# First feed-forward: its last eight weight tiles taken by token halves, with the first half's attention, router and row scatter placed beside the second half

**Profiler page.** The page is one execution under the profiler, slowest core; times in us unless marked ns, Lnnn a source line. Parts: engine busy times, 40 slices in busy tenths (PEclk is TensorE's granted clock), DMA queues, the critical chain, the costliest instruction groups (busy, mean ns, idle before and its releaser), DMA issues.

```text
span 1001.0 us, 17168 instructions
## 1 busy us (share of the span) xinstructions
PE 860.3 (86%) x6369; PEld 530.3 (53%) x6369; DVE 678.1 (68%) x1405; ACT 523.3 (52%) x842; POOL 326.5 (33%) x258
## 2 busy tenths in 40 slices
PE   5988999877448778887988999889899899999997
PEld 3434555455326656564544554555455555565654
DVE  7995889779856777274345579667777657744444
ACT  4733355445336887155568743573456785433232
POOL 2631333321773555203035671102354335100000
PEclk9998999979768999897679999999999999999999
DMA  8982433310256876502013453111465445433332
GB/s 275 328 303 74 133 116 111 89 48 1 107 177 212 246 238 187 191 26 64 2 48 111 127 181 93 60 49 33 131 185 160 126 127 161 154 97 101 105 96 89
DMA packets 60207, 129.12 MB, mean 129 GB/s; under 512 B 9283, under 2 KB 25041, under 8 KB 60130
## 3 DMA queue, kind: packets, MB, share of 16 engines
q1 hardware_dynamic: 55522, 119.17, 38.3%
q0 software_dynamic: 4608, 8.94, 2.4%
HBM read 83.95 MB, written 48.27 MB: 132 GB/s over the span
## 4 chain that ended last, share of the span: by engine, by line
PE 48%; DVE 16%; issue 15%; ACT 10%; POOL 5%; DMA 5%; SPq 1%; POOLq 0%; ACTq 0%; DVEq 0%
PE ps L1476 17%; PE ps L1492 8%; DMA arena<-seats 4%; PE ps L1837 2%; PE ps L1563 2%; PE ps L1413 2%; DVE x L2322 2%; PE ps L1823 2%; PE ps L1662 2%; PE ps L1757 1%; POOL seats L745 1%; PE ps L1667 1%; POOL arena L704 1%; ACT arena L1314 1%; DVE stats L2044 1%
## 5 line engine op out<-in xcount | busy, mean ns | idle before, releaser
L1476 PE MATMUL ps<-turned_buf,W 128*128 128x512 f16 x576 | 135.3, 385 | 2.3 <-POOL W L767 1.4
L1476 PE MATMUL ps<-turned_buf,wb 128*128 128x512 f16 x576 | 133.9, 382 | 2.5 <-DVE ctx_sb L2306 2.0
L2306 DVE SCALAR_TENSOR_TENSOR ctx_sb<-ps,ctx_sb 128x512 f32<-128x512 f32 x96 | 66.2, 690 | 100.1 <-PE ps L1476 72.4
L2313 DVE TENSOR_TENSOR ctxT<-ctx_sb,ctxT 128x512 f16<-128x512 f32 x96 | 70.4, 733 | 65.3 <-ACT ctxT L1024 64.8
L764 POOL TENSOR_SCALAR W<-W 128x768 f32<-128x768 f32 x32 | 69.1, 2160 | 130.2 <-ACT wb L1036 68.9
L1024 ACT ACTIVATE ctxT<-ctx_sb 128x512 f16<-128x512 f32 x96 | 60.2, 627 | 93.9 <-DVE ctx_sb L2306 93.8
L1016 ACT ACTIVATE ctx_sb<-ps 128x512 f32<-128x512 f32 x96 | 57.2, 596 | 91.7 <-PE ps L1476 91.5
L1476 PEld LDWEIGHTS ps<-turned_buf,W 128*128 128x128 f16 x576 | 56.1, 100 | 65.1 <-issue 6.9
L1413 PE MATMUL ps<-turned_buf,W 128*128 128x512 f16 x360 | 88.0, 398 | 2.8 <-DVE turned_buf L2279 2.8
L1476 PEld LDWEIGHTS ps<-turned_buf,wb 128*128 128x128 f16 x576 | 55.6, 99 | 63.5 <-DVE ctx_sb L2306 3.5
L752 POOL DMA_INDIRECT slots<-arena x64 | 62.9, 982 | 49.7 <-ACT arena L1087 36.8
(11 more groups left out here) (414 smaller groups left out, 1711.6 us busy)
## 6 DMA issues: line engine op xcount, KB each, us to landing
W<-in_w SPq DMA_DIRECT2D x77, 384.0 KB, 3.6
seats<-k_st SPq DMA_DIRECT2D x8, 1152.0 KB, 10.9
arena<-seats SPq DMA_DIRECT2D x32, 288.0 KB
kept<-W SPq DMA_DIRECT2D x24, 384.0 KB, 4.2
kept<-wb SPq DMA_DIRECT2D x24, 384.0 KB, 4.2
W<-kept SPq DMA_DIRECT2D x24, 384.0 KB, 2.9
wb<-kept SPq DMA_DIRECT2D x24, 384.0 KB
wb<-in_w SPq DMA_DIRECT2D x18, 384.0 KB, 4.4
```

The costliest lines, as they stand in the source:

```text
L1476: last = nc.tensor.matmul(bank(4 + n), w4[k % 4][:, w, n * D + c * P:n * D + (c + 1) * P], x16[:, i, c, half * HALF:(half + 1) * HALF], st ...
L2306: nc.vector.scalar_tensor_tensor(h_g[:, g % 2, :], bank(5), 1.0 / WSCALE, h_s[:, g % 2, :], ALU.mult, ALU.mult).then_inc(sem("gated"), 1)
L2313: nc.vector.tensor_tensor(h_16[:, g % 2, 1, :], h_g[:, g % 2, :], h_16[:, g % 2, 0, :], ALU.subtract)\
```

**Starting point.**

| what | value |
|---|---|
| median of 3 runs (lowest, highest) | 1000.72 us (997.31, 1002.75) |
| the profiled execution's own time | 1002.8 us |
| its span | 1001.0 us |
| granted TensorE clock, mean | 0.939 of full speed |
| busy PE, DVE, ACT, POOL | 86%, 68%, 52%, 33% |
| first matmul of the first feed-forward (gate and up) | 75.2 us |
| span 200 to 225, 225 to 250, 250 to 275, 275 to 300: PE busy | 17.65, 19.31, 10.65, 12.44 us |
| the same: granted clock | 0.80, 0.93, 0.74, 0.64 |
| the same: POOL busy | 5.31, 3.89, 17.43, 19.20 us |
| span 400 to 425: DVE busy, ACT busy | 5.88, 2.53 us |

**Computes.**

```python
x = x + tanh(g_xattn[0]) * _L0_xattn_ref(...)                       # recurrence over the sequence
x = x + tanh(g_ffn[0]) * _L0_ffn_ref(_layernorm(x), ...)            # 8 experts of 176, top 2, and a shared one of 352
x = x + tanh(g_xattn[1]) * _L1_xattn_ref(_layernorm(x), ctx_2048, mask)
x = x + tanh(g_ffn[1]) * _L1_ffn_ref(_layernorm(x), ...)            # 32 experts of 128, top 4, seats, and a shared one
...
# _L1_xattn_ref
attn = softmax(where(mask, hidden @ ctx.T * scale, -1e30))
out = attn @ ctx
# _L1_ffn_ref
h = rmsnorm(hidden); logits = h @ gate_w.T; scores = softmax(logits)
topk_w, topk_ids = top_k(scores, 4)                                  # normalised to sum 1
buf[expert, pos] = h[tok]         # pos: number of the row among those of its expert, rows past 256 are dropped
out = residual + sum of w * expert(buf) + shared(h)
```

**Patch.** The first six weight tiles go as before, both halves on each tile. The last eight go first with half A alone (units 12 to 19), their splits being kept in spare regions of SBUF, and then with half B alone (units 20 to 27, in the tile order 12, 13, 6, ..., 11). In the second group gate and up have one PSUM bank each (1 and 3) instead of two. The sum of half A is complete after unit 19, and its residual sum, norm, scores, softmax, values and RMS statistics are placed among units 20 to 27. Behind the units, half A's router, choice, seats and 16 scatters alternate with half B's attention; seats are numbered by halves. The products for the keys of later layers (key_out), part of the key splits (k3_lo 3 to 7) and the four steps of weight_scales are placed in new positions, most of them behind the units. The loops of tiles are written out.

```diff
+        PAIRS = 6
+        SPLIT_LAST = 2
+        BY_HALF = NT0 - PAIRS
+        SECOND = 2 * PAIRS + BY_HALF
+        UNITS = [(k, h) for k in range(PAIRS) for h in range(2)] + [(k, 0) for k in range(PAIRS, NT0)] + \
+            [(k, 1) for k in list(range(NT0 - SPLIT_LAST, NT0)) + list(range(PAIRS, NT0 - SPLIT_LAST))]
...
@@ POOL @@
-            weigh_hidden()
-
+            for u in range(SECOND - 3):
+                weigh(u)
...
+            masks(1)
+            inv_sqrt_2(2, 1)
...
+            scatter(0, 0)
+            inv_sqrt_2(3, 1)
+            for i in range(1, TOP1):
+                scatter(i, 0)
...
             for i in range(TOP1):
-                for t in range(B):
-                    if i == 0 and t % 4 == 0:
-                        pool.wait_ge(sem("seat"), 2 + t // 4)
-                    nc.gpsimd.indirect_dma_start(seats, ...
+                scatter(i, 1)
...
@@ PE @@
+                for u in range(4, SECOND + 1):
+                    gate_up(u)
+                    down(u - 2)
+                down(SECOND - 1)
+                gate_up(SECOND + 1)
+                for u in range(SECOND + 2, 2 * NT0):
+                    gate_up(u)
+                    if u == SECOND + 4:
+                        a1_scores(0)
+                    if u == SECOND + 6:
+                        a1_values(0)
+                    down(u - 2)
+                    if u == SECOND + 3:
+                        turn_2(2, 0)
+                    if u == SECOND + 5:
+                        a1_turn(0)
...
@@ DVE @@
+            def first_half(k):
+
+                u = PAIRS + k
+                gated(u)
+                if k + 1 < NT0:
+                    gu_lo(k + 1)
+                    down_lo(k + 1)
+                key_work(2 * PAIRS - 2 + k - PAIRS)
+                h_lo(u)
...
+            for u in range(SECOND, 2 * NT0):
+                if u == SECOND + 5:
+                    a1_sums(0)
...
+                gated(u)
+                if u > SECOND:
+                    h_lo(u - 1)
+                if u == SECOND:
+                    link(add_ffn(0)(0))
+                    sample(0)
...
+            normalised_2(2, 1)
+            softmax_arg(1, slice(0, 4), A1_BANKS[0][0], E1)
+            k3_lo(4)
+            a1_arg(1)
+            softmax_out(1, slice(0, 4), E1)
+            pick(0)
+            number(0)
+            seat(0)
...
+            pick(1)
+            number(1)
+            seat(1)
+            k3_lo(7)
+            for half in range(2):
+                shared_gated(half)
+            for half in range(2):
+                shared_lo(half)
+            for part in range(4):
+                weight_scales(part)
```

More of the change, by code:

```diff
@@ L224, in build @@
         f_b = ar.take([B, E0])
+        routing_end = ar.at
+        ar.at -= T + 2 * B * E0 * E0 + 3 * B * E0
+        a1_mask = ar.take([4, S])
+        a1_neg = ar.take([4, S])
+        a1_p = ar.take([4, S])
+        a1_pT = ar.take([4, S])
+        a1_s = ar.take([6, B])
+        assert ar.at <= routing_end
+        ar.at = routing_end
         m_x = ar.take([B, E1 + 8])
@@ L528, in for_later, with routing_rows @@
                 sp.dma_start(wq_f, a["wqp3"]).then_inc(sem("wqp_in"), 16)
+            def routing_rows(k, cols):
+                for lo, hi, row in PIECES[k]:
+                    sp.dma_start(wb[lo:hi, k % 2, cols], routed[0][row, cols].partition_broadcast(hi - lo))\
+                        .then_inc(sem("wb_in", k % 2), 16)
             def loads_0():
@@ L707, in weigh_hidden, with weigh @@
[L707 to L714, removed]
+            def weigh(u):
+                k, half = UNITS[u]
+                pool.wait_ge(sem("gated"), u + 1)
+                pool.wait_ge(sem("wb_in", k % 2), weights_in(u))
+                if u >= 2:
+                    pool.wait_ge(sem("h_lo"), u - 1)
+                nc.gpsimd.tensor_tensor(f_h[:, u % 2, :], f_g[:, u % 2, :], wb[:, k % 2, half * HALF:(half + 1) * HALF],
+                                        ALU.mult).then_inc(sem("h_full"), 1)
@@ L716, in _, with scatter @@
+            def scatter(i, h):
+                for t in range(4 * h, 4 * h + 4):
+                    nc.gpsimd.indirect_dma_start(seats, bass.IndirectOffsetOnAxis(ap=m_to[:, t, i:i + 1], axis=0),
+                                                 x_rows[:, t, :], None, bounds_check=E1 * CAPACITY - 1, oob_is_err=False)\
+                        .then_inc(sem("seated", i), 16)
             inv_sqrt(0)
@@ L973, in down_hi @@
[L973 to L984, removed]
-                else:
[L986 to L1008, removed]
+            def silu(u):
+                if u < SECOND:
+                    act.wait_ge(sem("gu_done"), u + 1)
+                else:
+                    act.wait_ge(sem("gate_mm"), u - SECOND + 1)
+                if u >= 2:
+                    act.wait_ge(sem("gated"), u - 1)
+                nc.scalar.activation(f_s[:, u % 2, :], bank(gate_bank(u)), ACT.Silu, scale=1.0 / WSCALE).then_inc(sem("silu_done"), 1)
@@ new lines, in h_hi @@
+            def h_hi(u):
+                k, half = UNITS[u]
+                act.wait_ge(sem("h_full"), u + 1)
+                if k < PAIRS:
+                    if k >= 2 and half == 0:
+                        act.wait_ge(sem("down_done"), k - 1)
+                elif u < 2 * PAIRS + 2:
+                    act.wait_ge(sem("down_done"), PAIRS - 1)
+                elif u < SECOND + 2:
+                    act.wait_ge(sem("first_half_out"), u - 2 * PAIRS - 1)
+                else:
+                    act.wait_ge(sem("down_done"), PAIRS + u - SECOND - 1)
+                nc.scalar.activation(hidden(u)[:, 0, :], f_h[:, u % 2, :], ACT.Copy).then_inc(sem("h_hi"), 1)
@@ new lines, in shared_h, with tile @@
+            def shared_h(half):
+                act.wait_ge(sem("gated"), halves(1) + half + 1)
+                act.wait_ge(sem("down_done"), tiles(1))
+                nc.scalar.activation(f_h16[:, 0, 0, half * HALF:(half + 1) * HALF], f_g[:, half, :], ACT.Copy).then_inc(sem("h_hi"), 1)
+            def tile(k, beside):
+                down_hi(k)
+                silu(2 * k)
+                if k + 1 < PAIRS:
+                    gu_hi(k + 1)
+                else:
+                    gu_hi(k + 1)
+                    down_hi(k + 1)
+                beside(2 * k - 2)
+                h_hi(2 * k)
+                silu(2 * k + 1)
+                beside(2 * k - 1)
+                h_hi(2 * k + 1)
@@ L1136, in key_hi @@
+            K3_HI_AT = {14: (0,), 15: (1,), 16: (2,)}
             def key_hi(i):
[L1138 to L1143, removed]
-            first_tile()
-            for k in range(1, NT0):
-                tile(0, k, beside=key_hi)
-            for n in range(KEY_GROUPS[0]):
-                key_out(n)
-            turned(2, xT_of, (0,))
@@ L1151, in _ @@
-            down_hi(1, 0)
-            for n in range(KEY_GROUPS[0], KEY_GROUPS[1]):
-                key_out(n)
[L1154 to L1160, removed]
-                    .then_inc(sem("a1_pT"), 1)
@@ L1162, in _ @@
-            for n in range(KEY_GROUPS[1], KEY_GROUPS[2]):
-                key_out(n)
-            turned_16(3, lambda c: normw[:, c:c + 1])
-            router_exp(1)
-            def last_keys():
-                for n in range(KEY_GROUPS[2], KEY_GROUPS[3]):
-                    key_out(n)
-            tile(1, 0, last=True, meanwhile=last_keys)
+                for b in K2_HI_AT.get(i, ()):
+                    k2_hi(b)
+                for b in K3_HI_AT.get(i, ()):
+                    k3_hi(b)
@@ new lines, in turned_2, with turned_3 @@
+            def turned_2(h):
+                act.wait_ge(sem("turn"), 4 + place_of(2, h) + 1)
+                for c in range(KD):
+                    nc.scalar.activation(xT_half[:, c, :], bank(2 * c + h), ACT.Copy).then_inc(sem("turned"), 1)
+            def turned_3(h):
+                act.wait_ge(sem("turn"), 4 + place_of(3, h) + 1)
+                for c in range(KD):
+                    nc.scalar.activation(x16[:, 0, c, h * HALF:(h + 1) * HALF], bank(2 * c + h), ACT.Copy, scale=normw[:, c:c + 1])\
+                        .then_inc(sem("turned"), 1)
@@ new lines, in a1_exp, with a1_turned @@
+            def a1_exp(h):
+                act.wait_ge(sem("a1_arg"), h + 1)
+                nc.scalar.activation(a1_p, a1_p, ACT.Exp).then_inc(sem("a1_p"), 1)
+            def a1_turned(h):
+                act.wait_ge(sem("a1_turn"), h + 1)
+                nc.scalar.activation(a1_pT.rearrange("p b s -> p (b s)"), bank(A1_BANKS[h][1]), ACT.Copy).then_inc(sem("a1_pT"), 1)
+            first_tile()
+            for k in range(1, PAIRS):
+                tile(k, key_hi)
+            for k in range(PAIRS, NT0):
+                first_half(k, key_hi)
@@ new lines, in _ @@
+            for u in range(SECOND, 2 * NT0):
+                if u == SECOND + 5:
+                    a1_exp(0)
+                silu(u)
+                if u > SECOND:
```

(190 more changed lines are left out.)

559 lines of the change are left out of this document (290 added, 269 removed).

**Estimate beforehand.** It took as bound PE until about 204 us, then the serial chain from norm to seats, then POOL's row scatter and a busy DVE. Terms of -13, -10, +8, +5 and +2 summed to -8 us: 992 us, range 978 to 1005.

**After the run.** The kernel now needs 1.1% more time.

The changed kernel took 1011.25 us (median of 4, 1009.09 to 1012.03) against 1001.01 us for the kernel before on the same chip: a ratio of 1.0108, with a 95% interval of 1.0078 to 1.0138. It is slower by about 1%. The profiled spans are 1009.2 and 1001.0 us, so the two traces show 8.2 us of it.

A forecast was written before the change was run, and what follows sets the result against it.

The forecast's parts named there:

- -13 (scatter): Before the fourth expert: half A's scatter starts some 25 us sooner, removing some 13 us of waiting for scatters.
- -10 (the stretch between units and experts): DVE work between units and experts: about 12 us less, about 8 us more; with fewer waits, 10 us taken off.
- +8 (half A's attention on PE): Among the units, while PE is the limit: half A's transposes, scores and values add about 8 us on PE.
- +5 (the ring in eight units): Units 12 to 19: each tile's split waits in DVE behind gated, about 4.8 us a unit against 4.2; 5 us more.
- +2 (stalls): Stalls from single banks and waits for the norm may add 2 us.
- with fewer waits in its chain: Between units and experts: the reason given, beside the changed amount of DVE work, for taking 10 us off.
- The prediction's own way to a loss: DVE, not the scatter, holds the first expert; units stall on DVE and POOL at each inserted attention step: 1004 us.

**Why the prediction was wrong.**

The main cause of the measured 1% is the order of the work on DVE and ACT in two places, which lost more than the overlap gained. In the first place, units 12 to 19, DVE takes the split of the next weight tile (its separation into fp16 high and low parts) behind the present tile's product. In the second, behind the seat numbers, DVE stands still for eight key copies on ACT and then does weight_scales. Taking the split ahead of silu and product, putting the shared expert's hidden halves ahead of the key copies, and moving weight_scales beside PE's work, with the rest of the change left as it is, brought the kernel from 1.0108 to 0.9992 of the time before. The last two alone brought it to 1.0045.

The prediction summed -13 (scatter), -10 (the stretch between units and experts), +8 (half A's attention on PE), +5 (the ring in eight units) and +2 (stalls) to -8 us. The traces give -4.7 from the first expert to the last, +3.8 for the stretch, -1.2 for units 20 to 27, where the terms of +8 and +2 both lie, and +9.5 for units 12 to 19. Another +2.4 us stand ahead of unit 12, for which it had no term. Together they are +9.8 us at the last expert. The steps that failed are the first two: the wait for the scatter and "with fewer waits in its chain".

- **The scatter, -13: the premise was wrong.** The scatter did start 25 us sooner behind the units, as forecast (23.6 us after the last of them instead of 49.0). But it was read that the first three experts took 22.9 us against 3.3 us each later because they waited for rows. The marks were misread: the turns of rows at 278.39 and 301.32 us are those of the second and the fifth expert. The first is at 267.84 and the fourth, which needs the last scatters, at 299.11. And the code runs the first three experts one behind the other, each with a gate, an activation and a down product that wait for each other. With half of the scatters left out of the kernel before each of them still took about 9 us, from the first to the fourth expert 27.5 instead of 30.0 us. The changed kernel, whose rows were all early, took 27.3 us. So the early rows give about 2.7 us there. The 2.0 us that the later experts are shorter lie within the spread of that stretch among kernels with all rows (93.7 to 97.2 us). The kernel with half of the scatters was also 4.4 us faster in the later experts, with less traffic; how much of this is waiting for rows is open.
- **The stretch behind the units, -10: the wrong sign.** The count of work was right. It said 12 us of DVE work less and 8 more; from the last unit to the first expert DVE's stretch grew by 3.8 us while its idle time grew from 5.0 to 12.7, so the work fell by 3.9. What failed is "with fewer waits in its chain". Half B's chain alone left DVE idle for 3.6 us before its scores (the work of both halves had filled such gaps before), for 2.0 us while the inverse root of the RMS norm stood in POOL's queue behind four scatters, and for 4.5 us behind eight key copies on ACT. And the added work was priced fairly but stood where nothing hid it: weight_scales (4.9 us) between the seats and the first expert, beside PE's work before. The wait of 4.5 and the 4.9 us make up nearly all of the 10.0 us that this part lost. With both removed, the stretch from the last unit to the first expert was 6.2 us shorter than before.
- **The ring in units 12 to 19, +5: foreseen, its size right by luck.** The ring is gate and up, silu, product, the next tile's split, and gate and up again. Its period was forecast as 4.8 us against 4.2 in all eight units. It was 4.78 against 3.90, but in six of them: 5.3 us. Two errors cancelled. The other 4.2 us of the 9.5 had no term: PE stood for 2.6 us ahead of unit 13, where key work on DVE came before the split, and the 12 matmuls behind it took 4.32 instead of 2.75 us.
- **Half A's attention on PE, +8, and stalls, +2: wrong.** Its transposes, scores and values took some 5.5 us of PE among units 20 to 27, and no stall from single banks or the norm shows there. The stretch from unit 20 to the end of the units became 1.2 us shorter all the same. The kernel before stood still in it for 5.7 us (0.3 to 3.0 at a time), waiting for the low halves; with the down products two units behind the gates in the new order 1.4 us of this are left.
- **Ahead of unit 12: no term.** Two refining steps of the key norms in one place held PE for 2.4 us, and the matmuls behind were slow; units 4 to 12 took 3.9 us more. The first four units ran 2.4 us faster in this trace, which is not the change's doing, so only part of it shows. Spreading the steps again gave 2.0 us back in these units and nothing in the time.
- **The prediction's own way to a loss.** It said that DVE, not the scatter, holds the first expert, and that the units stall at each inserted attention step. The first half was right; DVE held the first expert in the kernel before as well. The second was not: the units stalled elsewhere. Its 1004 us keep the gains of 13 and 10 us, though its condition takes the first away; the time was 1011 us.

Open is the rest. With all three edits the units still end 8.6 us later than before (212.33 against 203.72). The stretch behind them gives 6.2 us back and the experts 4.3, so the gains of the overlap are about half of the 23 us forecast and are nearly eaten. The stand of 2.0 to 2.75 us ahead of unit 13 outlived both the split's new place and the spread refinements.

**What to carry to other kernels.**

When a chain is to be hidden beside other work, count two things apart: the work that moves, and what had filled the gaps of the chain that stays. Half a chain has half the work but nearly all of the hand-offs. When loads or splits go from one per two units to one per unit, draw the ring that the new order makes (matmul, activation, product, split, matmul) and put the split of the next tile ahead of what the present tile waits for. A series of slow first steps is to be explained from the code's order before it is put down to a late input.

**What the runs showed of the hardware.**

- A DVE operation with two inputs in SBUF that starts while POOL multiplies two SBUF tiles is held until that product is done. The low half of the down weights took 1.49 us in the changed kernel, from 157.03 to 158.52, while POOL worked from 156.59 to 158.24, and 0.42 us where POOL was idle. With the split moved ahead it took 0.42 us again in these units, and the key work behind it took 1.76 instead of 0.68 us: the 1.07 us were not saved, they went to the next such operation. The Trainium skill, "SBUF — State Buffer", section "SBUF: two separate sides", calls the port pair that DVE and GpSimd share "an exclusive lock, not a bandwidth split"; by that rule, the trace agrees.
- A longer stand of PE did not always cost more clock. In the changed kernel PE was idle for 2.64 us ahead of unit 13, and the granted clock was 0.66 of full speed from 141 to 146 us, a mean over time at the lower (1.2 GHz) and the upper level (2.4 GHz): twelve matmuls took 4.32 us. With the split edit alone 2.05 us of idle time at this unit were followed by twelve matmuls in 4.45 us. With the refining steps of the key norms spread PE was idle for 2.75 us at the same unit, the granted clock behind it stayed at 1.00, and twelve matmuls took 2.76 us. The last kernel differs from the others in what PE did before as well: it stood for 1.03 instead of 2.41 us at unit 7. Which of this decides is not shown.
